# The first attention's mask: from a matmul into the bank to VectorE's add with the maximum

**Profiler page.** One profiled execution on the slowest core, in us unless ns is written; L12 is line 12 of the kernel. 1 busy time (PEld: TensorE's weight loads), 2 busy tenths in 40 slices (PEclk: granted clock), 3 DMA queues, 4 the chain that ended last, 5 costly groups with the idle time before them and its releaser, 6 DMA issues.

```text
span 494.3 us, 10110 instructions
## 1 busy us (share of the span) xinstructions
PE 399.2 (81%) x3612; PEld 283.6 (57%) x3612; DVE 292.5 (59%) x875; ACT 271.3 (55%) x813; POOL 183.7 (37%) x295
## 2 busy tenths in 40 slices
PE   3857999999988988999944999158779999988733
PEld 0646777877776644556633998036555666655522
DVE  3153476667768777656561122735345666888985
ACT  3235666676767687877702433332656765555522
POOL 4185244424433221354471000788454422221211
PEclk9998999999999999999965999655799999999965
DMA  8990000000000030000003321100000000000001
GB/s 337 386 366 4 2 1 2 1 3 1 2 1 1 10 121 1 2 18 18 13 31 102 96 87 38 38 27 21 1 1 1 1 1 3 3 1 2 2 0 42
DMA packets 7135, 22.11 MB, mean 45 GB/s; under 512 B 1215, under 2 KB 3503, under 8 KB 6575
## 3 DMA queue, kind: packets, MB, share of 16 engines
q1 hardware_dynamic: 6063, 19.38, 10.7%
q0 software_dynamic: 1024, 2.10, 1.4%
HBM read 14.59 MB, written 6.88 MB: 43 GB/s over the span
## 4 chain that ended last, share of the span: by engine, by line
PE 61%; ACT 10%; POOL 9%; DVE 8%; issue 6%; DMA 3%; SPq 0%; POOLq 0%; DVEq 0%; ACTq 0%
PE bank L839 7%; PE bank L911 6%; PE bank L869 5%; PE bank L1034 4%; ACT prob L562 4%; PE bank L857 3%; PE bank L1025 3%; DVE mx L1239 3%; PE bank L822 3%; PE bank L920 3%; PE bank L879 3%; POOL moe_rows L485 3%; PE bank L810 3%; PE bank L906 3%; PE bank L801 2%
## 5 line engine op out<-in xcount | busy, mean ns | idle before, releaser
L1239 DVE TENSOR_REDUCE mx<-bank 128x4 f32<-128x512 f32 x96 | 64.8, 686 | 43.2 <-PE bank L839 28.8
L562 ACT ACTIVATE prob<-bank,mx 128x128 f32<-128x128 f32 x256 | 82.4, 387 | 9.2 <-DVE mx L1239 9.2
L547 ACT ACTIVATE probT<-bank 128x512 f32<-128x512 f32 (+1 forms) x72 | 41.6, 578 | 34.9 <-PE bank L869 31.3
L465 POOL TENSOR_TENSOR prob<-prob,rden 128x512 f32<-128x512 f32 x32 | 33.3, 1040 | 70.6 <-DVE rden L1263 70.6
L869 PE MATMUL bank<-pack,prob 128*128 128x128 f32 x256 | 41.0, 283 | 10.5 <-POOL prob L465 5.8
L438 POOL TENSOR_SCALAR rstd<-mv 128x1 f32<-128x1 f32 x64 | 13.2, 206 | 86.9 <-DVE mv L1215 83.2
L440 POOL TENSOR_TENSOR rstd<-rstd,minus_half 128x1 f32<-128x1 f32 x72 | 40.6, 564 | 6.0
L547 ACT ACTIVATE xnT<-bank 128x128 f32<-128x128 f32 x48 | 13.6, 284 | 47.2 <-PE bank L801 47.2
L869 PEld LDWEIGHTS bank<-pack,prob 128*128 128x128 f32 x256 | 28.4, 143 | 18.7 <-POOL prob L465 6.8
L459 POOL TENSOR_SCALAR xn<-pack,mv,rstd 128x128 f32<-128x128 f32 x40 | 33.1, 827 | 7.1 <-POOL rstd L440 6.9
L485 POOL DMA_INDIRECT moe_rows<-yrows_d,row_of x16 | 16.0, 999 | 51.8 <-DMA yrows_d<-o_n 47.8
(11 more groups left out here) (229 smaller groups left out, 980.8 us busy)
## 6 DMA issues: line engine op xcount, KB each, us to landing
yrows_d<-moe_rows SPq DMA_DIRECT2D x2, 1510.0 KB, 21.5
pack<-pack_d SPq DMA_DIRECT2D x1, 2112.0 KB, 15.8
expert<-experts_d SPq DMA_DIRECT2D x4, 514.0 KB, 9.4
pack<-experts_d SPq DMA_DIRECT2D x4, 514.0 KB, 4.2
pack<-pack_d SPq DMA_DIRECT2D x1, 2048.0 KB, 10.5
xrows_d<-moe_rows SPq DMA_DIRECT2D x1, 1080.0 KB, 21.6
moe_rows<-xrows_d SPq DMA_DIRECT2D x8, 135.0 KB, 3.0
yrows_d<-o_n SPq DMA_DIRECT2D x8, 135.0 KB, 1.8
```

The costliest lines, as they stand in the source:

```text
L465: pool.tensor_tensor(part, part, r.to_broadcast([P, GH, P]), ALU.mult).then_inc(E[A0]["norm"].sem, 1)
L547: act.activation(dst, src, ACT.Identity if kw else ACT.Copy, **kw).then_inc(E[layer][name].sem, 1)
L562: act.activation(prob[:, g % 2, P * j:P * j + P], bank[S_BANK[g % 2]][:, P * j:P * j + P], ACT.Exp, bias=mx[:, g % 2, j:j + 1], **kw).then ...
L1239: dve.tensor_reduce(out, bank[S_BANK[g % 2]][:, :].rearrange("p (h t) -> p h t", h=GH), AX.X, ALU.max, negate=True).then_inc(E[layer]["max ...
```

**Timings so far.**

| what | before |
|---|---|
| median of 3 runs | 497.72 us (496.0 to 500.36) |
| the profiled execution | 496.39 us, span 494.3 us |
| busy: TensorE, VectorE, ScalarE, GpSimd | 399.2, 292.5, 271.3, 183.7 us |
| mask products (bf16, 128x512), all layers | 64, of 0.38 us |
| maxima over a score bank, all layers | 96, of 0.69 us |

**Reference program.**

```python
scores = jnp.einsum('bhsk,bhtk->bhst', q, k) / jnp.sqrt(jnp.float32(hk))
causal = jnp.triu(jnp.ones((s, s), dtype=bool), k=1)
mask = causal[None, None, :, :] | padding_mask[:, None, :, :]
scores = jnp.where(mask, NEG, scores)          # NEG = -1e30
attn = jax.nn.softmax(scores, axis=-1)
ctx = jnp.einsum('bhst,bhtv->bhsv', attn, v)
```

**Change tried.** The mask products of the first attention are left out, and each score product starts and ends its own accumulation. The queries get the opposite sign, so that the bank holds negated scores. VectorE adds the negated mask (+1e30 where masked) to the four heads of a bank, one instruction for each head, writes the sum back in place, and the same instruction reduces it to its minimum, which is the negated maximum of the scores. The exponential reads with scale -1. The second attention keeps its mask products.

```diff
                 for j in range(GH):
-                    kw = dict(accum_out=den0[:, g % 2, j:j + 1]) if layer == A0 else {}
+                    kw = dict(accum_out=den0[:, g % 2, j:j + 1], scale=-1.0) if layer == A0 else {}
                     act.activation(prob[:, g % 2, P * j:P * j + P], bank[S_BANK[g % 2]][:, P * j:P * j + P], ACT.Exp,
                                    bias=mx[:, g % 2, j:j + 1], **kw).then_inc(E[layer]["probs"].sem, 1)
...
-                evac(qT[:, it.k, 512 * c:512 * c + 512], bank[R_BANK[1]][:, :], A0, "q_sb", scale=float(DK0) ** -0.5)
+                evac(qT[:, it.k, 512 * c:512 * c + 512], bank[R_BANK[1]][:, :], A0, "q_sb", scale=-float(DK0) ** -0.5)
...
             def scores0(it, c):
                 for a in range(2):
-                    mask_scores(it, A0, 2 * c + a)
+                    claim(it, A0, f"s{2 * c + a}")
                 wait(pe, A0, "q_sb", it, 1 + c)
                 wait(pe, A0, "k_sb", it, 1 + c)
...
                         mm_ = pe.matmul(bank[S_BANK[a]][:, P * i:P * i + P], qT[rows, it.k, t], k0[rows, it.k, t],
-                                        start=False, stop=(i == GH - 1))
+                                        start=True, stop=True)
...
             def top_of(it, layer, g):
 
                 wait(dve, layer, "scores", it, g + 1)
+                if layer == A0:
+                    if it.rep == 0 and g == 0:
+                        dve.wait_ge(prep_dve, 2)
+                    for j in range(GH):
+                        part = bank[S_BANK[g % 2]][:, P * j:P * j + P]
+                        lowest = dve.tensor_tensor_reduce(part, part, neg0[:, it.b, :], 1.0, -3 * NEG, ALU.add, ALU.min, mx[:, g % 2, j:j + 1])
+                    lowest.then_inc(E[A0]["max"].sem, 1)
+                    return
...
-                dve.scalar_tensor_tensor(neg0[:, :, :], mask0_u8[:, :, :], NEG,
+                dve.scalar_tensor_tensor(neg0[:, :, :], mask0_u8[:, :, :], -NEG,
                                          col["causal"].rearrange("p (a t) -> p a t", a=1).to_broadcast([P, B, P]),
-                                         ALU.mult, ALU.min).then_inc(prep_dve, 1)
+                                         ALU.mult, ALU.max).then_inc(prep_dve, 1)
```

More of the change, by code:

```diff
@@ L801, in xt, with mask_scores @@
                 pe.transpose(bank[R_BANK[0]][:, 0:P], src, ident).then_inc(E[layer]["xt"].sem, 1)
-            def mask_scores(it, layer, g):
-                claim(it, layer, f"s{g}")
+            def mask_scores(it, g):
+                claim(it, A1, f"s{g}")
                 if it.rep == 0 and g == 0:
-                    if layer == A0:
-                        pe.wait_ge(prep_dve, 2)
-                    pe.wait_ge(pool_const, 3 if layer == A0 else 5)
+                    pe.wait_ge(pool_const, 5)
                 pe.matmul(bank[S_BANK[g % 2]][:, :].rearrange("p (h t) -> p h t", h=GH), identb[:, :],
-                          (neg0 if layer == A0 else neg1)[:, bass.ds(it.b, 1), :].to_broadcast([P, GH, P]), start=True, stop=False)
+                          neg1[:, bass.ds(it.b, 1), :].to_broadcast([P, GH, P]), start=True, stop=False)
             def scores0(it, c):
                 for a in range(2):
-                    mask_scores(it, A0, 2 * c + a)
+                    claim(it, A0, f"s{2 * c + a}")
                 wait(pe, A0, "q_sb", it, 1 + c)
@@ L829, in scores @@
                     if layer == A1:
-                        mask_scores(it, layer, 2 * c + a)
+                        mask_scores(it, 2 * c + a)
                     else:
@@ L1648 @@
         woT_0=tiles(a["L0_xattn_Wo"].T),
-        causal=np.where(part[None] > part[:, None], f(NEG), f(0)), kiota=everywhere(part.astype(f)),
+        causal=np.where(part[None] > part[:, None], f(-NEG), f(0)), kiota=everywhere(part.astype(f)),
         utri=(part[:, None] < part[None]).astype(f),
```

**After the run.** The kernel needs nearly the same time, 0.41% less.

The changed kernel takes 495.82 us (median of 20 runs, 492.98 to 496.91), the kernel before 496.94 us in 20 runs (495.19 to 500.42). The medians differ by 1.1 us, the means by 2.0 us. The ratio over all runs is 0.9959, 95% interval 0.9939 to 0.9978: 2.0 us less, between 1.1 and 3.0. The profiled execution of the changed kernel, one of its quicker ones (493.46 us), has a span of 491.6 us, that of before 494.3 us.

A forecast was written before the change was run, and what follows sets the result against it. The prediction took TensorE to set the pace in the first attention. Its terms, -6 us for the mask products and +2 and +2 us for VectorE's longer maximum, sum to -2 us: from 497.72 to 495.8 us, range 491 to 502 us.

The forecast's parts named there:

- Removing the mask products: First attention, TensorE's chain between 44 and 151 us: 14 mask-pair entries of 0.43 us go, worth up to 6 us.
- VectorE's price for a group: Four new instructions of 270 to 320 ns replace one 685 ns maximum: 0.4 to 0.6 us more for each group.
- That price on the chain beside the feed-forward: From 90 us, the maximum ahead of the gating product TensorE awaits lengthens about four steps by 0.4 to 0.6 us: 2 us.
- The wait for a free bank: Elsewhere scores wait for exponentials to free their bank; a longer maximum takes back a mask pair's 0.43 us: another 2 us.
- The feared other side: VectorE has 3 us more per step, its later items come late, feed-forward steps lengthen 1 to 1.5 us: about 503 us.

**Why the prediction was right, and where its steps were wrong.**

The main cause: the stage is bound by TensorE, and two pairs of mask products, 0.43 us each on its chain, leave every step, while VectorE's longer maximum costs 0.35 us a group and lies on the chain only once in a step, and only beside the feed-forward. With the mask products left out and nothing put in their place the kernel took 489.71 us, 6.9 us less than before; with VectorE's add and the mask products kept it took 498.63 us, 1.8 us more; the change with both took 495.82 us, 2.0 us less than before. A step here is the time from one output projection of the first attention to the next. The forecast of 495.8 us was met, but not by three right terms, and the exact figure is luck: it took 2 us off a median of 497.72 us from three runs of the kernel before, and 20 runs gave 496.94. By the medians the change brought 1.1 us, by the ratio 2.0 us (1.1 to 3.0).

- **Removing the mask products, forecast as 6 us.** Confirmed for the steps in the middle. With them left out alone, five steps were shorter by 0.86 or 0.87 us each and the next to last by 0.7, and the experts after the two attentions started 5.4 us earlier. The forecast had counted 14 entries of them on the chain; those of the first and the last steps brought less. The first output projection started at 58.27 us before and 58.30 us after, for two reasons that cancel. From GpSimd's normalization, which ends the first long wait, to that projection the chain took 20.23 us before and 19.71 us after, so the two entries between 44 and 53 us were worth 0.52 us. But that normalization came 0.55 us later (38.75 against 38.20 us), and almost all of that was there already at VectorE's copy of the values (24.84 against 24.30 us), behind TensorE's slower pace in the first 24 us of this execution. A kernel with the new instruction and the mask products together showed that slower pace too (the last section).

- **VectorE's price for a group, forecast as 0.4 to 0.6 us.** Measured 0.35 us, from 0.61 to 0.96 us to the next instruction. The step that was off is the pace of neighbours: 270 to 320 ns for each of four was taken, and they follow each other every 0.25 us, though one of them is listed with 321 ns and a read of 140 ns. The forecast also set against them the old maximum's listed 685 ns, where the next instruction starts after 0.61 us; with the new group 0.12 us or more too long and the old one 0.07 us too long, a part of the error cancelled. The Trainium skill, on the page "VectorE: DVE Perf Modes" in the section "Two Vector instructions with no wait between them", says that an operation which also writes out its accumulator is two instructions. The trace agrees, with 120 adds and 120 reads between 30 and 200 us, and shows that the read overlaps the next head's add.

- **That price on the chain beside the feed-forward, forecast as 2 us for four steps.** The place was right. TensorE's transposes for the second group write the bank that holds the feed-forward's second projection, and that is free once VectorE has made the gating product, which stands behind the first group's maximum. TensorE's wait there grew from 0.37 to 0.73 us a step. The step was 0.35 to 0.36 us longer than with the mask products left out alone, in three steps: 1.1 us. In the fourth such step the path from the scores through the maximum to the exponentials lies on the chain itself, and it was 0.42 us longer than with the mask products left out alone; with the new instruction and the mask products together it was 0.42 us longer than before. That makes 1.5 us for four steps, where the forecast had counted 0.5 us each. The last step was another 0.39 us longer than with the mask products left out alone, but only 0.11 us longer with the new instruction and the mask products together, and the new instruction isn't on the changed kernel's chain there; so that is not shown to be its price.

- **The wait for a free bank, forecast to take back another 2 us.** This step failed. In the steps ahead of the feed-forward, where it should have shown, the changed kernel gained 0.87 and 0.86 us, as much as without VectorE's longer maximum, and with VectorE's add and the mask products together these steps kept 16.46 and 16.19 us. There was slack between the maximum and the exponentials, which ScalarE's copies made: before, a third group's maximum ended at 71.63 us and its exponentials began at 72.03; after, it ended at 71.38 and they began at 71.42. The longer maximum used up the slack and nothing more. A wait for the exponentials is in the traces, but it doesn't stop TensorE's products: between 85 and 142 us the weight loads of the score products waited for them three times, 2.3 us together, in the kernel without mask products, with the new instruction as without it, and the score products themselves didn't wait. The term was 2 us in the forecast and 0 in these steps.

- **What filled the gap.** Up to the experts the changed kernel stands 2.7 us behind the one without mask products and without the add (262.81 against 260.11), and 2.7 us ahead of before. Of the first 2.7 us, 1.5 are the price on the chain above; 0.39 is the last step, 0.3 lies ahead of the first projection and 0.5 behind the last one, none of them traced to the change. By whole times the difference is 0.9959 - 0.9862 = 0.0097, or 4.8 us, with 1.8 us either way, so up to 2 us more may lie in later layers, which none of the kernels edits, but that is hardly clear of the noise: the two profiled executions differ by 3.9 us, 1.2 of them behind the start of the experts. (Without any mask the first attention gives other values, and the experts other tokens, which may have a part in it.) From the first expert's transposition to the first transposed scores of the fourth layer single executions took 111.03 us before, 111.11 in the changed kernel, 109.91 with the mask products left out alone, 109.37 with the new instruction and the mask products together, and 114.00 and 110.84 in the changed kernel and the one before with the gating product moved. Of the 2.9 us by which 114.00 is above 111.11, 2.3 lie between two groups of score products (369.18 to 375.66 us, against 368.70 to 372.87), where the granted clock was 0.50 from 370 to 376 us and 1.00 in the changed kernel without the move. So what filled the gap stays open; the forecast had no term for it, and its sum agreed with the measured time in part by luck.

- **The feared other side, VectorE too full, 503 us.** It did not come. In the stretch from 95 to 110 us VectorE went from 11.74 to 12.10 of 15 us, and with the gating product moved ahead of the maximum TensorE's wait for it was gone although VectorE was no less busy (12.51 us). The order in VectorE's list cost, not its load: with that move the two kernels differed by the full 0.86 us in each step beside the feed-forward, and by 4.7 us in all (2.4 us either way). The move gained nothing in all, though: under the wait for the gating product lay one for ScalarE's copy of the keys, and one step further on TensorE's products ran at a granted clock of 0.50 to 0.86 and lost 1.4 us.

**What to carry to other kernels.**

When work moves from the full engine to one with idle time, price it at the one place where the receiving engine's result is waited for, not by its total: here 32 groups of 0.35 us are 11 us of VectorE's time, and four groups stand on the chain between 60 and 160 us. Read that place in the chain of waits, and read too what ends the wait just under it, since a cheaper or reordered instruction gains only down to that floor (0.4 us here, of a wait of 0.73). Look also at what a removed wait does to the next one: here the early gating product joined two waits of TensorE into one of 2.92 us, its granted clock was low in the products behind it, and that cost 1.4 us, more than the 1.2 us gained. Several small instructions back to back are to be sized by the distance between their starts in the timeline, not by their listed durations.

**What the hardware showed that was not expected.**

- The new instruction keeps up a pace of 0.25 us for 128 elements in each partition with its input and its output both in the score bank, though listed with 321 ns. Four of them and their reads take 0.96 us, where one maximum over the same 512 elements takes 0.61 us to the next instruction.
- A granted clock of 0.50, which is 1.2 of 2.4 GHz, in the middle of the stage made one mask product 0.61 us in place of 0.39 and 16 score products 2.01 us in place of 1.09. It stood behind waits of TensorE of 2.92 us in one piece in one trace, and of 0.71 and 1.50 us around one product in the other; with 1.82 and 1.18 us and 1.7 us of products between them, the clock stayed at 1.00.
- The clock recorded at the start differs between executions, and not with the mask products: from 16 to 20 us it was 1.00 before, 0.50 in the changed kernel, 0.50 with the mask products left out alone, 0.50 with the add and the mask products together, and 1.00 in both kernels with the gating product moved. Of before and of the changed kernel, in this order:

```profile
16.00:20.00 4.00, 2.85 (x12) 2.30 (x12) 0.00 (x0) 0.87 (x2) 0.00 (x0) 1.00 0.99 403
```

```profile
16.00:20.00 4.00, 2.85 (x13) 2.30 (x12) 0.00 (x0) 0.88 (x2) 0.00 (x0) 0.50 0.97 396
```

TensorE was busy 2.85 us in both. The eight projections that start at 19.07 us before and at 18.94 us after take nearly twice what they take later in the stage (1.16 us), whatever that row says:

```profile
19.07 2.08 PE L911 MATMUL bank<-xnT,pack 128*128 128x128 f32 x8 [0.37 <-ACT xnT L547]
```

```profile
18.94 2.07 PE L909 MATMUL bank<-xnT,pack 128*128 128x128 f32 x8 [0.37 <-ACT xnT L547]
```

So at the start the recorded clock isn't a measure of TensorE's pace; the products' own durations are. The two that follow do differ, 1.42 us before and 1.91 us after, and 1.92 us in the changed kernel with the gating product moved, where the recorded clock is 1.00. VectorE's copy behind them starts 0.54 us later after the change, and the chain hands that on to GpSimd's preparation.
